# Turning cached keys with DRAM runs and a block transpose on DVE, one gather a step, and the head loop written out

## The chip, the cores and the metric

One core of a Trainium2 chip. Its engines are TensorE (PE, matrix products and transposes into PSUM; PEld are its weight loads), VectorE (DVE), ScalarE (ACT), GpSimd (POOL) and SyncE (SP, which only issues DMAs here). Each runs its own list of instructions, and semaphores order them. The metric is the device time of one execution in microseconds; the kernel before was run three times.

## The reference

Eight batches of 128 tokens, 512 features, all in float32. First a linear layer with a LoRA adapter chosen by batch, with a residual; then attention over a paged cache of 512 positions and the 128 new tokens, with a residual:

```
x = x + (x W^T + b + 2 (x A[adapter]) B[adapter])
q, k, v = x Wq^T, x Wk^T, x Wv^T        # 32 query heads, 8 key heads, D = 128
q, k = rope(rmsnorm(q)), rope(rmsnorm(k))
k_all = concat(k_cache[block_table], k)  # 16 pages of 32 positions + 128 new tokens
v_all = concat(v_cache[block_table], v)
scores = q k_all^T / sqrt(128); cached positions >= cache_seqlens are masked
x = x + softmax(scores) v_all Wo^T
```

Four query heads share a key head, so the attention falls into 8 groups (key heads) times 8 batches.

## The kernel before, in words

A **step** s = 8 g + b is one group g and one batch b, 64 in all. In a step PE does the scores of four query heads (128 queries x 640 keys), the projection of q, k and v for the next step, the output projection of the step before, the transposes of the probabilities, and the products with the values. Full precision is had from three reduced-precision products: each operand is split into a high part (a copy on ACT) and a low part (a subtraction on DVE, for weights and values partly on POOL); `split3` (L266) issues the three.

The order of work is written by hand, one list for each engine; there is no planner. In a step the lists are, as far as the change touches them:

- PE (`group`, L447): scores of head 0 and 1; `transpose_cache` (L373), four transposes of the cached keys of the next step into a PSUM bank; the projection of q; scores of heads 2 and 3; the projection of k and v; `project_out`; 16 transposes of the probabilities (L414), which wait for `prob_ready` of each head; transposes of q; then the products with the values.
- DVE (L834): `maximum` of head 0 (L788, scores plus mask, with the row maximum); the low split of the output before; `maximum` 1; `inverse` 0 (L799); `cache_lo` (L771), the low split of the cached keys; `inverse` 1; `maximum` 2 and 3; rope work; `inverse` 2 and 3; low splits of the probabilities.
- ACT (L617): `exp` 0; `cache_hi` (L556), the high split of the cached keys; `exp` 1; the copy of q and its four squares; `exp` 2 and 3; high splits.
- POOL (L974): `gather` of the step after the next, four indirect DMAs (L892) of 128 rows of 1 KB (a key and a value); `split_v`; `normalise` of heads 0 and 1 (L910); `rope_q1` (L926); `normalise` 2 and 3; `rms_of`; in batch 6 two weight splits (L932).
- SP (L302): for each group one load of its projection weights and one of its output weights.

The cached keys and values of two steps are held (`kv_raw`, two slots). Row indices stand in `idx`; at the end of each group POOL adds the distance to the next head. Group 0 and group 7 are written out, and groups 1 to 6 are a loop on each engine (`over_groups`, L250). `wait_apart` (L257) is a wait followed by an increment of a semaphore that nobody waits for.

The part ahead of step 0 does the linear layer of the eight batches, the rope tables, the masks, and the first splits. There POOL gathers the LoRA factors and the first pages, and SP loads inputs in the order of its list.

Of the kernel before, what the change touches and what calls it, by code (L numbers as in the profile page):

```python
# [40 lines left out]
CT = L // P  # L41
NT = CT + 1
# [17 lines left out]
def cond_resid_kernel(nc, x, xT, WT, bias, lora_A, lora_B, wqkv, wo, kv, ident, rope_rows, keys, ints, out):  # L60
    with ExitStack() as ctx:
# [29 lines left out]
        idx_f = sb("idx_f", [P, B * CT])  # L91
        idx = sb("idx", [P, B * CT], I32)
# [47 lines left out]
        h_b = sb("h_b", [R + 1, 4, P])  # L140
        b_two = sb("b_b", [R + 1, 2, HID])
        b_b = [b_two[:, 0], b_two[:, 1], rot[0:R + 1, 0:HID]]
        NB = len(b_b)
# [20 lines left out]

        ints_in = sem("ints_in")
# [15 lines left out]
        idx_step = sem("idx_step")  # L181
# [4 lines left out]
        idx_ready = sem("idx_ready")  # L186
        ones_ready = sem("ones_ready")
# [58 lines left out]
        apart = sem("apart")  # L246
# [10 lines left out]
        def wait_apart(eng, semaphore, value):  # L257

            eng.wait_ge(semaphore, value)
            eng.sem_inc(apart)  # L260

        def gathered(a, b):

            return (a - b) * (8 * CT) + (b // 2 + 1) * (16 * CT)
# [9 lines left out]
        def _(sp):  # L274
            for k in range(KT):
                sp.dma_start(lw[:, k], WT[:, k]).then_inc(lw_in[k], 16)
                if k == 0:
                    sp.dma_start(small_i[:], ints).then_inc(ints_in, 16)
# [23 lines left out]
            with sp.Fori(1, HK) as g:  # L302
                sp.wait_ge(wqkv_lo_pool, g * HALF_K)
                sp.wait_ge(wqkv_lo_dve, g * HALF_K)
                sp.dma_start(wqkv_raw[:], wqkv[bass.ds(g, 1)].rearrange("a p t n -> p (a t) n")).then_inc(wqkv_in, 16)
                sp.wait_ge(wo_lo_ready, g * REP)
                sp.dma_start(wo_raw[:], wo[bass.ds(g, 1)].rearrange("a p t n -> p (a t) n")).then_inc(wo_in, 16)
# [7 lines left out]
        def _(pe):  # L315
            def lora_h(b):
# [4 lines left out]
                if b == B - 1:  # L321
                    pe.wait_ge(kc_lo, 1)
# [720 lines left out]
```

## Time and profile before

| | |
|---|---|
| median of three runs | 1206.68 us |
| the three runs | 1206.68, 1218.66, 1206.05 us |
| the profiled execution, first to last instruction (span) | 1216.6 us |
| PE, DVE, POOL, ACT busy | 96%, 77%, 72%, 62% of the span |
| mean granted clock of PE | 0.992 of full |
| DMA | 64.41 MB, 53 GB/s on the mean |

The profile is of one execution; what lies around its span is not given, and the highest of the three runs is 2.1 us above the span. Busy shares are means over the span; what a change is worth is read from the timelines of one step and from the waits. In a timeline an instruction can begin before the one ahead of it ends, since PE and DVE are pipelined; the distance from start to start is what counts. In a row of a wait, the engine and tile that waited stand left of the arrow and what released it right of it.

### The profile page before, as it was taken

What the parts mean: (1) busy time and instruction counts of PE and PEld (TensorE: products, weight loads), DVE (VectorE), ACT (ScalarE), POOL (GpSimd) and SP (SyncE); (2) the same over time, 40 slices, a digit from 0 to 9 for tenths busy, and PEclk for the clock granted to TensorE, in tenths of its full rate; (3) what the DMA queues carried; (4) which work ended last, traced back from release to release, by engine and by line L of the source; (5) the groups of instructions that cost most, each with busy time, mean ns of one, the idle gap of its engine ahead of it and who ended that gap; (6) DMA issues with size and microseconds to landing.
All of it is one profiled execution on the core that took longest, in us unless ns stands there. A gap on an engine that the chain in (4) does not pass through costs nothing.

```text
span 1216.6 us, 22618 instructions
## 1 busy us (share of the span) xinstructions
PE 1170.3 (96%) x6864; PEld 1016.9 (84%) x6864; DVE 939.5 (77%) x2294; ACT 759.8 (62%) x2017; POOL 873.2 (72%) x957
## 2 busy tenths in 40 slices
PE   7889999999989999899999999899998999999997
PEld 5578888888878888788888888788887888888886
DVE  6678778877878778787787777787786878887875
ACT  3356666765756667566576567576665656766663
POOL 6677778777777778676786777777786776877752
PEclk9799999999999999999999999999998999999999
DMA  5231112111022002011122100210111210111100
GB/s 206 70 136 57 36 36 77 63 36 36 19 88 70 27 27 87 28 61 35 36 73 68 36 27 27 89 62 27 35 54 54 70 34 20 35 36 46 42 27 27
DMA packets 19783, 64.41 MB, mean 53 GB/s; under 512 B 5203, under 2 KB 5459, under 8 KB 17622
## 3 DMA queue, kind: packets, MB, share of 16 engines
q0 software_dynamic: 12800, 34.10, 9.4%
q1 hardware_dynamic: 6726, 28.58, 6.4%
q8 instruction: 67, 1.10, 0.4%
q14 instruction: 46, 0.38, 0.1%
q10 hardware_dynamic: 144, 0.26, 0.1%
HBM read 60.82 MB, written 2.10 MB: 52 GB/s over the span
## 4 chain that ended last, share of the span: by engine, by line
PE 88%; DVE 4%; issue 3%; POOL 3%; DMA 1%; ACT 1%; POOLq 0%; SPq 0%; DVEq 0%; ACTq 0%
PE ps_s L414 12%; PE ps_r L268 11%; PE ps_r L270 11%; PE ps_r L269 11%; PE ps_o L268 6%; PE ps_s L268 6%; PE ps_o L270 6%; PE ps_o L269 6%; PE ps_s L269 6%; PE ps_s L270 6%; PE ps_r L376 2%; PE ps_r L383 2%; DVE prob L788 1%; POOL prob L910 1%; DMA wqkv_raw<-wqkv 1%
## 5 line engine op out<-in xcount | busy, mean ns | idle before, releaser
L788 DVE CUSTOM_DVE_ANT_0 prob<-ps_s,mask 128x640 f32<-128x640 f32 x256 | 210.2, 821 | 200.4 <-PE ps_s L270 168.9
L910 POOL TENSOR_SCALAR prob<-prob,inv_sum 128x640 f32<-128x640 f32 x256 | 235.4, 927 | 175.6 <-DVE inv_sum L799 175.6
L892 POOL DMA_INDIRECT kv_raw<-kv,idx x256 | 258.0, 1008 | 94.2 <-issue 76.3
L570 ACT ACTIVATE prob<-prob,neg_max,rs 128x640 f32<-128x640 f32 x256 | 236.4, 924 | 136.3 <-DVE neg_max L794 124.2
L579 ACT ACTIVATE pT_hi<-ps_s 128x512 fp32r<-128x512 f32 x256 | 139.2, 598 | 132.6 <-PE ps_s L414 132.6
L414 PE MATMUL ps_s<-eye,prob 128*128 128x128 f32 x1280 | 173.7, 276 | 11.5 <-POOL prob L910 11.5
L414 PEld LDWEIGHTS ps_s<-eye,prob 128*128 128x128 f32 x1280 | 146.7, 141 | 43.3 <-POOL prob L910 25.4
L268 PE MATMUL ps_r<-wqkv_hi,x1T_hi 128*128 128x512 f32 (+1 forms) x512 | 179.6, 351 | 0.0
L270 PE MATMUL ps_r<-wqkv_hi,x1T_lo 128*128 128x512 f32 (+1 forms) x512 | 173.7, 339 | 0.0
L268 PE MATMUL ps_s<-kT_hi,qT_hi 128*128 128x320 f32 x512 | 159.6, 312 | 14.1 <-issue 13.0
L269 PE MATMUL ps_r<-wqkv_lo,x1T_hi 128*128 128x512 f32 (+1 forms) x512 | 173.2, 338 | 0.0
L674 DVE TENSOR_TENSOR pT_lo<-ps_s,pT_hi 128x512 fp32r<-128x512 f32 x256 | 164.1, 682 | 4.0 <-ACT pT_hi L579 1.8
L269 PE MATMUL ps_s<-kT_lo,qT_hi 128*128 128x320 f32 x512 | 158.9, 310 | 0.0
L270 PE MATMUL ps_s<-kT_hi,qT_lo 128*128 128x320 f32 x512 | 158.8, 310 | 0.0
L268 PEld LDWEIGHTS ps_s<-kT_hi,qT_hi 128*128 128x128 f32 x512 | 96.6, 189 | 22.5 <-issue 15.9
L268 PE MATMUL ps_o<-pT_hi,v_hi 128*128 128x512 f32 x256 | 112.0, 438 | 0.1
L583 ACT ACTIVATE oT_hi<-ps_o 128x512 fp32r<-128x512 f32 x64 | 38.2, 597 | 118.0 <-PE ps_o L270 118.0
L270 PEld LDWEIGHTS ps_r<-wqkv_hi,x1T_lo 128*128 128x128 f32 x512 | 96.7, 189 | 12.0
L269 PEld LDWEIGHTS ps_r<-wqkv_lo,x1T_hi 128*128 128x128 f32 x512 | 97.1, 190 | 8.9
L268 PEld LDWEIGHTS ps_r<-wqkv_hi,x1T_hi 128*128 128x128 f32 x512 | 97.2, 190 | 8.7
L268 PE MATMUL ps_r<-wo_hi,oT_hi 128*128 128x512 f32 x256 | 101.1, 395 | 1.4 <-DVE oT_lo L674 1.4
L269 PEld LDWEIGHTS ps_s<-kT_lo,qT_hi 128*128 128x128 f32 x512 | 96.9, 189 | 5.5
(159 smaller groups left out, 2697.7 us busy)
## 6 DMA issues: line engine op xcount, KB each, us to landing
wqkv_raw<-wqkv SPq DMA_DIRECT2D x8, 1536.0 KB, 6.9
wo_raw<-wo SPq DMA_DIRECT2D x8, 1024.0 KB, 4.8
kv_raw<-kv,idx POOLq DMA_INDIRECT x256, 2.8
out<-acc SPq DMA_DIRECT2D x8, 256.0 KB
wo_raw<-WT SPq DMA_DIRECT2D x4, 256.0 KB, 4.8
acc<-x SPq DMA_DIRECT2D x1, 1024.0 KB, 5.6
acc<-x SPq DMA_DIRECT2D x4, 256.0 KB, 3.5
acc<-xT SPq DMA_DIRECT2D x3, 256.0 KB, 5.8
```

Of the source, the lines that this page charges most:

```text
L268: pe.matmul(o, w_hi, m_hi, start=first, stop=False)
L269: pe.matmul(o, w_hi, m_lo, start=False, stop=False)
L270: return pe.matmul(o, w_lo, m_hi, start=False, stop=last)
L376: mm = pe.transpose(ps_r[:, MISC, t * P:(t + 1) * P], kv_raw[:, b % 2, t, 0:D], eye[:])
L414: mm = pe.transpose(ps_s[:, t % 4, h * P:(h + 1) * P], prob[:, h, t * P:(t + 1) * P], eye[:])
L570: nc.scalar.activation(prob[:, h], prob[:, h], ACT.Exp, scale=rs[:, b % 2, h:h + 1], bias=neg_max[:, h:h + 1], accum_out=row_sum[:, h:h + ...
L579: nc.scalar.activation(pT_tiles[t][0], ps_s[:, t % 4], ACT.Copy).then_inc(p_hi, 1)
L583: nc.scalar.activation(oT_hi[:], ps_o[:], ACT.Copy).then_inc(o_hi, 1)
L674: return v.tensor_tensor(dst, whole, hi.bitcast(F32), ALU.subtract)
L788: v.tensor_tensor_reduce(out=prob[:, h].rearrange("p (a n) -> p a n", a=2), in0=ps_s[:, 2 * (h % 2):2 * (h % 2) + 2, 0:NH], in1=mask[:, b] ...
L892: q.indirect_dma_start(out=kv_raw[:, b % 2, t], out_offset=None, in_=kv, in_offset=bass.IndirectOffsetOnAxis(ap=idx[:, n:n + 1], axis=0)). ...
L910: q.tensor_scalar(prob[:, h], prob[:, h], inv_sum[:, h:h + 1], 1.0, ALU.mult, ALU.mult).then_inc(prob_ready, 1)
```

## The change

The cached keys are no longer turned on PE. One gather a step now fetches, for each of the 128 partitions, four adjoining cache positions (a quad) of a page, 4 KB in one row, so that keys lie in another order over the partitions, the mask's positions are put in the same order, and the row indices of all groups are computed at the start. SP stores the gathered keys to a DRAM scratch and loads them back with four DMAs of 128-byte runs, so that DVE's block transpose (each 32x32 block on its own) yields the keys with features on the partitions. The turned keys lie in SBUF, where they were in PSUM; the splits read them there. A third step's pages are gathered ahead: the gather moves behind `rope_q1`. All groups are written out, the SP loop too, and the extra increments of `wait_apart` are gone. The LoRA factor buffers get four slots.

```diff
-        idx_f = sb("idx_f", [P, B * CT])
-        idx = sb("idx", [P, B * CT], I32)
+        idx_f = sb("idx_f", [P, B])
+        idx = sb("idx", [P, HK, B], I32)
+        k_blocks = sb("k_blocks", [P, L])
+        k_turned = sb("k_turned", [P, L])
...
+        key_pos = wo_raw[:, 0]
+        k_bounce = nc.dram_tensor("k_bounce", (2, P, CT, D), F32).ap()
+        kv_quads = kv.rearrange("(r t) n -> r (t n)", t=CT)
...
-        def over_groups(eng, group):
-
-            group(0, True, False)
-            with eng.Fori(1, HK - 1) as g:
-                group(g, False, False)
-            group(HK - 1, False, True)
...
+        def over_groups(group):
+
+            for g in range(HK):
+                group(g, g == 0, g == HK - 1)
+
+        def arrived(s):
+
+            return 16 * (s // 2 + 1)
...
+            def turn_pages(s):
+
+                slot = s % 2
+                sp.wait_ge(kv_in[slot], arrived(s))
+                sp.dma_start(k_bounce[slot], kv_raw[:, slot, :, 0:D]).then_inc(k_out[slot], 16)
+                sp.wait_ge(k_out[slot], arrived(s))
+                if s:
+                    sp.wait_ge(kcT_done, s)
+                blocks = k_bounce[slot].rearrange("(u r) t (i a) -> i (r t) u a", u=NPP, a=PSIZE)
+                for i in range(PGRP):
+                    sp.dma_start(k_blocks[i * PSIZE:(i + 1) * PSIZE].rearrange("p (u a) -> p u a", a=PSIZE), blocks[i]).then_inc(k_in, 16)
...
             for b in (EARLY, EARLY + 1):
                 sp.dma_start(xT_b[b], xT[b]).then_inc(xT_in[b], 16)
+            turn_pages(0)
             sp.wait_ge(angles_ready, 1)
...
+            turn_pages(1)
+            turn_pages(2)
             sp.wait_ge(lin_done, B)
             sp.dma_start(wo_raw[:], wo[0]).then_inc(wo_in, 16)
...
+            for s in range(HK * B - 3):
+                g, b = s // B, s % B
+                if g < HK - 1 and b == 0:
+                    sp.wait_ge(wqkv_lo_pool, (g + 1) * HALF_K)
+                    sp.wait_ge(wqkv_lo_dve, (g + 1) * HALF_K)
+                    sp.dma_start(wqkv_raw[:], wqkv[g + 1]).then_inc(wqkv_in, 16)
+                if g < HK - 1 and b == 2:
+                    sp.wait_ge(wo_lo_ready, (g + 1) * REP)
+                    sp.dma_start(wo_raw[:], wo[g + 1]).then_inc(wo_in, 16)
+                turn_pages(s + 3)
...
-            def transpose_cache(a, b):
-                pe.wait_ge(kv_in[b % 2], gathered(a, b))
-                for t in range(CT):
-                    mm = pe.transpose(ps_r[:, MISC, t * P:(t + 1) * P], kv_raw[:, b % 2, t, 0:D], eye[:])
-                mm.then_inc(kcT_done, 1)
...
-                        transpose_cache(s + 1, bn)
                         project_q(bn, g + 1 if bn == 0 else None)
...
-                        if project_next:
-                            pe.wait_ge(kc_lo, s + 2)
                         project_out()
...
-                nc.scalar.activation(kT_hi[:, b % 2, 0:L], ps_r[:, MISC], ACT.Copy).then_inc(kc_hi, 1)
+                nc.scalar.activation(kT_hi[:, b % 2, 0:L], k_turned[:], ACT.Copy).then_inc(kc_hi, 1)
...
+            def quad_pages():
+
+                pages = table_f.rearrange("p (b t) -> p b t", t=CT)
+                v.tensor_tensor(table_diff[:], pages[:, :, 1:CT], pages[:, :, 0:CT - 1], ALU.subtract).then_inc(quad_step, 1)
+                for t in range(1, CT):
+                    v.tensor_scalar(quad_ge[:, t - 1:t], part_in_page, float(t * QUADS), None, ALU.is_ge).then_inc(quad_step, 1)
+                dve.wait_ge(quad_step, CT)
+                for t in range(1, CT):
...
+                v.tensor_scalar(idx_f[:], idx_f[:], float(QUADS), quad[:], ALU.mult, ALU.add).then_inc(quad_step, 1)
+                dve.wait_ge(quad_step, 3 * CT - 1)
+                v.tensor_copy(idx[:, 0], idx_f[:]).then_inc(kv_idx_ready, 1)
...
+            v.tensor_scalar(b_idx[:], adapter_f, float(R), part, ALU.mult, ALU.add).then_inc(idx_ready, 1)
+            quad_pages()
...
+                if batches[0] == 0:
+                    dve.wait_ge(keys_in, 16)
+                    for t in range(CT):
+                        v.tensor_copy(key_pos[:, t * P:(t + 1) * P].rearrange("p (i t r) -> p i t r", i=PGRP, t=CT),
+                                      key_t.rearrange("p (t i r q) -> p t i r q", t=CT, i=PGRP, q=CT)[:, :, :, :, t]).then_inc(pos_permuted, 1)
...
+            def transpose_cache(a, b):
+
+                dve.wait_ge(k_in, PGRP * 16 * (a + 1))
+                if a:
+                    dve.wait_ge(kc_lo, a)
+                v.transpose(k_turned[:].rearrange("p (t u r) -> p u r t", t=CT, u=CT * CT),
+                            k_blocks[:].rearrange("p (u r t) -> p u r t", u=CT * CT, t=CT)).then_inc(kcT_done, 1)
...
-                low(kT_lo[:, b % 2, 0:L], ps_r[:, MISC], kT_hi[:, b % 2, 0:L]).then_inc(kc_lo, 1)
+                low(kT_lo[:, b % 2, 0:L], k_turned[:], kT_hi[:, b % 2, 0:L]).then_inc(kc_lo, 1)
...
-                wait_apart(dve, scores_done, s * REP + h + 1)
+                dve.wait_ge(scores_done, s * REP + h + 1)
...
+                if b == B - 4:
+                    transpose_cache(0, 0)
...
                     maximum(s, b, 0)
                     if finish_before:
                         split_o(s - 1)
+                    if project_next:
+                        transpose_cache(s + 1, bn)
                     maximum(s, b, 1)
...
-            def gather(b):
-
-                for t in range(CT):
-                    n = b * CT + t
-                    q.indirect_dma_start(out=kv_raw[:, b % 2, t], out_offset=None, in_=kv,
-                                         in_offset=bass.IndirectOffsetOnAxis(ap=idx[:, n:n + 1], axis=0)).then_inc(kv_in[b % 2], 16)
+            def gather(s):
+
+                q.indirect_dma_start(out=kv_raw[:, s % 2].rearrange("p t n -> p (t n)"), out_offset=None, in_=kv_quads,
+                                     in_offset=bass.IndirectOffsetOnAxis(ap=idx[:, s // B, s % B:s % B + 1], axis=0)).then_inc(kv_in[s % 2], 16)
...
+            pool.wait_ge(k_out[0], 16)
+            pool.wait_ge(vc_ready, 2)
+            gather(2)
...
                     if project_next:
                         rope_q1(s + 1, bn)
+                    if gather_next:
+                        if s == 0:
+                            pool.wait_ge(idx_step, HK - 1)
+                        pool.wait_ge(k_out[(s + 1) % 2], arrived(s + 1))
+                        pool.wait_ge(vc_ready, (s + 2) * 2)
+                        gather(s + 3)
                     normalise(s, 2)
```

## Rows read from the trace of the kernel before

**Rows 1.** The page: engine busy us, share of span, instructions.
```profile
PE 1170.3 (96%) x6864; PEld 1016.9 (84%) x6864; DVE 939.5 (77%) x2294; ACT 759.8 (62%) x2017; POOL 873.2 (72%) x957
```
**Rows 2.** Timeline of PE, one step: start us, us, engine line op tiles, count.
```profile
605.04 0.60 PE L376 MATMUL ps_r<-eye,kv_raw 128*128 128x128 f32 x4
605.72 0.39 PE L269 MATMUL ps_r<-wqkv_lo,x1T_hi 128*128 128x512 f32 x1
605.95 0.40 PE L270 MATMUL ps_r<-wqkv_hi,x1T_lo 128*128 128x512 f32 x1
...
614.25 2.08 PE L414 MATMUL ps_s<-eye,prob 128*128 128x128 f32 x16
616.17 0.60 PE L383 MATMUL ps_r<-eye,rot 128*128 128x128 f32 x4
```
**Rows 3.** Waits: total us, times, longest; whole span, then 246 to 333 us.
```profile
PE ps_s L268 <- issue: 13.0, 5, 2.8
...
PEld ps_s L414 <- POOL prob L910: 1.0, 5, 0.2
```
**Rows 4.** Timeline of PE at a repeat of the group loop, and in the step before it.
```profile
631.61 0.38 PE L414 MATMUL ps_s<-eye,prob 128*128 128x128 f32 x2
635.06 0.60 PE L383 MATMUL ps_r<-eye,rot 128*128 128x128 f32 x4
...
639.31 0.39 PE L270 MATMUL ps_o<-pT_hi,v_lo 128*128 128x512 f32 x1
642.35 0.41 PE L268 MATMUL ps_s<-kT_hi,qT_hi 128*128 128x320 f32 x1 [2.65 <-issue]
```
**Rows 5.** Timeline of POOL in that long step (batch 7).
```profile
625.99 0.64 POOL L903 TENSOR_SCALAR v_hi<-kv_raw 128x512 fp32r<-128x512 f32 x1
```
**Rows 6.** Timeline of DVE in the step of rows 2; brackets: idle before, releaser.
```profile
606.11 0.81 DVE L788 CUSTOM_DVE_ANT_0 prob<-ps_s,mask 128x640 f32<-128x640 f32 x1
608.26 0.17 DVE L799 RECIPROCAL inv_sum<-row_sum 128x1 f32<-128x1 f32 x1 [0.41 <-ACT prob L570]
609.52 0.82 DVE L788 CUSTOM_DVE_ANT_0 prob<-ps_s,mask 128x640 f32<-128x640 f32 x1 [1.09 <-PE ps_s L270]
```
**Rows 7.** Timeline of ACT in the same step.
```profile
608.48 0.60 ACT L538 ACTIVATE qk<-ps_r 128x512 f32<-128x512 f32 x1 [0.25 <-PE ps_r L270]
610.64 0.93 ACT L570 ACTIVATE prob<-prob,neg_max,rs 128x640 f32<-128x640 f32 x1 [0.24 <-DVE neg_max L794]
```
**Rows 8.** Timeline of POOL in the same step.
```profile
604.92 0.95 POOL L892 DMA_INDIRECT kv_raw<-kv,idx  x1 [0.30 <-issue]
609.45 1.31 POOL L926 TENSOR_TENSOR rot<-qk,cos_q 128x512 f32<-128x512 f32 x1
612.67 1.97 POOL L910 TENSOR_SCALAR prob<-prob,inv_sum 128x640 f32<-128x640 f32 x2 [1.91 <-DVE inv_sum L799]
```
**Rows 9.** Groups by line and shape: count, busy us, mean ns, idle before.
```profile
L708 DVE TENSOR_SCALAR prob<-prob 128x512 f32<-128x512 f32 x2 | 0.9, 426 | 0.1
L674 DVE TENSOR_TENSOR pT_lo<-prob,pT_hi 128x512 fp32r<-128x512 f32 x1 | 1.7, 1745 | 0.0
L763 DVE TENSOR_TENSOR rot<-qk,sin_k 128x64 f32<-128x64 f32 x64 | 46.4, 724 | 0.0
```
**Rows 10.** DMA queues: packets, MB, share of 16 engines; whole span, then 16.5 to 19.2 us.
```profile
q0 software_dynamic: 12800, 34.10, 9.4%
q1 hardware_dynamic: 6726, 28.58, 6.4%
...
q0 software_dynamic: 64, 0.07, 7.1%
```
**Rows 11.** DMA to landing: KB, median us; then one issue on SP (timeline).
```profile
kv_raw<-kv,idx POOLq DMA_INDIRECT x256, 2.8
...
4.15 0.43 SPq L281 DMA_DIRECT2D eye<-ident  x1
```
**Rows 12.** Timeline of POOL at the start: first gather for step 1.
```profile
64.29 1.12 POOL L892 DMA_INDIRECT kv_raw<-kv,idx  x1 [0.30 <-issue]
```

More of the change, by code:

```diff
@@ L41 @@
 CT = L // P
+QUADS = PSIZE // CT
+PGRP = P // PSIZE
 NT = CT + 1
@@ L139, in cond_resid_kernel @@
         b_idx = sb("b_idx", [P, B], I32)
[L140 to L143, printed above, removed]
+        NB = 4
+        h_all = sb("h_all", [P, P])
+        b_all = sb("b_all", [P, HID])
+        h_b = [h_all[slot * PSIZE:slot * PSIZE + R + 1] for slot in range(NB)]
+        b_b = [b_all[slot * PSIZE:slot * PSIZE + R + 1] for slot in range(NB)]
         lw, lw_hi, lw_lo = wo_raw, wo_hi, wo_lo
@@ L186, in cond_resid_kernel @@
         idx_ready = sem("idx_ready")
+        quad_step = sem("quad_step")
+        kv_idx_ready = sem("kv_idx_ready")
+        idx_step = sem("idx_step")
+        pos_permuted = sem("pos_permuted")
         ones_ready = sem("ones_ready")
@@ L347, in lora_out @@
                 pe.wait_ge(h_ready, b + 1)
-                pe.matmul(lin_bank[b], h_b[:, b % 4], b_b[b % NB], start=False, stop=True).then_inc(lin_done, 1)
+                pe.matmul(lin_bank[b], h_b[b % NB], b_b[b % NB], start=False, stop=True).then_inc(lin_done, 1)
             def transpose_x1(b):
@@ L489, in group @@
                             pe.wait_ge(acc_done, s)
-                        else:
-                            pe.wait_ge(kc_lo, s + 2)
                         transpose_k(s + 1)
@@ L494, in group @@
                         times_v(s, b, t)
-            over_groups(pe, group)
+            over_groups(group)
             pe.wait_ge(o_lo, HK * B)
@@ L655, in group @@
                         split_wqkv(g + 1, (2, 3))
-            over_groups(act, group)
+            over_groups(group)
             split_o(HK * B - 1)
@@ L684, in _ @@
             then(v.tensor_scalar(a_idx[:], adapter_f, float(P), part, ALU.mult, ALU.add))
-            then(v.tensor_scalar(b_idx[:], adapter_f, float(R), part, ALU.mult, ALU.add))
-            then(v.tensor_scalar(idx_f[:], table_f, float(PSIZE), part_in_page, ALU.mult, ALU.add))
-            v.tensor_copy(idx[:], idx_f[:]).then_inc(idx_ready, 1)
+            v.tensor_scalar(b_idx[:], adapter_f, float(R), part, ALU.mult, ALU.add).then_inc(idx_ready, 1)
+            quad_pages()
             split_xT(0)
@@ L712, in masks @@
             def masks(batches):
[L714 removed]
+                if batches[0] == 0:
+                    dve.wait_ge(keys_in, 16)
+                    for t in range(CT):
+                        v.tensor_copy(key_pos[:, t * P:(t + 1) * P].rearrange("p (i t r) -> p i t r", i=PGRP, t=CT),
+                                      key_t.rearrange("p (t i r q) -> p i t r q", t=CT, i=PGRP, q=CT)[:, :, :, :, t]).then_inc(pos_permuted, 1)
+                    dve.wait_ge(pos_permuted, CT)
                 for b in batches:
[L716 removed]
+                    then(v.tensor_scalar(mask[:, b, 0:L], key_pos, seq_f[:, b:b + 1], MASKED, ALU.is_ge, ALU.mult))
                 then(v.memset(mask[:, batches[0]:batches[-1] + 1, L:NKEY], 0.0))
@@ L877, in group @@
                         split_wqkv(g + 1)
-            over_groups(dve, group)
+            over_groups(group)
             split_o(HK * B - 1)
@@ L949, in _ @@
                 gather_B(b)
+            pool.wait_ge(kv_idx_ready, 1)
             gather(0)
+            for g in range(1, HK):
+                q.tensor_scalar(idx[:, g], idx_f[:], float(g * PAGES * QUADS), 1.0, ALU.add, ALU.mult).then_inc(idx_step, 1)
             pool.wait_ge(consts_in, 32)
@@ L977, in group @@
                     project_next = not (last and b == B - 1)
-                    gather_next = not (last and b >= B - 2)
-                    bn, bg = (b + 1) % B, (b + 2) % B
-                    if gather_next:
-                        if bg == 0:
-                            wait_apart(pool, kv_in[bn % 2], gathered(s + 1, bn))
-                            q.tensor_scalar(idx_f[:], idx_f[:], float(PAGES * PSIZE), 1.0, ALU.add, ALU.mult).then_inc(idx_step, 1)
-                            wait_apart(pool, idx_step, g * 2 + 1)
-                            q.tensor_copy(idx[:], idx_f[:]).then_inc(idx_step, 1)
-                            pool.wait_ge(idx_step, g * 2 + 2)
-                        pool.wait_ge(kcT_done, s + 1)
-                        wait_apart(pool, vc_ready, (s + 1) * 2)
-                        gather(bg)
+                    gather_next = not (last and b >= B - 3)
+                    bn = (b + 1) % B
                     if project_next:
@@ L1004, in group @@
                         split_wqkv(g + 1)
-            over_groups(pool, group)
+            over_groups(group)
 def kernel(**inputs):
```

41 lines of the change are left out of this document (16 added, 25 removed).

## The prediction

> **What bounds the kernel now.** The page first: TensorE (PE) is busy 96% of the span and no other engine over 77% [rows 1]. A mean hides stages, so PE's timeline of one step comes next [rows 2]. A step is one (group, batch) pair. From step to step PE's same instruction comes back after 17.36 us, 614.25 to 631.61 [rows 2, 4], with hardly a hole: the 16 transposes of the probabilities start at 614.25 and the next kind follows at 616.17, 1.92 later [rows 2]. In those 1.92 lies one wait of 0.2 for POOL's last normalise; over five steps it comes five times, 1.0 in all [rows 3]. So PE sets the pace, and one chain (scores, maximum, exp, inverse, normalise) ends 0.2 us behind it. Two larger holes are seen in the waits and around 640 us. At each of the five repeats of the group loop PE stands between 639.31 and 642.35, and nothing the trace shows is awaited [rows 3, 4]. In the step of batch 7 the stretch from the first transpose to the next kind lasts 635.06 - 631.61 = 3.45 us instead of 1.92 [rows 4], because POOL has split weights and then issued four gathers, and reaches the value split only at 625.99 [rows 5]. There are seven such steps, one at each group's end.
>
> **The change, part by part.**
>
> *Four PE transposes a step go.* From the first of them at 605.04 to the second projection matmul at 605.72 pass 0.68 us [rows 2]; without them the first projection matmul would stand at 605.04 and the second 0.23 later, the usual distance (605.72 to 605.95), so 0.45 a step. The 63 in the loop are 28 us, if nothing else is late.
>
> *DVE gets a block transpose T between maximum 0 and maximum 1.* The trace has none. Bounds from rows of 128x512 on DVE: 0.43 (the fastest) and 1.75 (one that stood against POOL) [rows 9]. I take 0.65: the maximum takes 0.81 for 640 columns [rows 6], which is 0.65 for 512, and POOL reads nothing beside it at that time. What is queued behind it: maximum 1 moves from 606.11 to 606.76, exp 1 with it, inverse 1 from 608.26 to 608.9. Maximum 2 started at 609.52, when its scores came, after idle times of 0.41 and 1.09 [rows 6]. Its scores now come 0.45 earlier, at 609.07, so the slack of 1.50 less 0.45 less 0.65 is still 0.4, and maximum 2 keeps up with PE. The high split on ACT and the low split on DVE read the turned keys from SBUF instead of PSUM; I cost that at nothing within the 0.4 (rival A is where it isn't).
>
> *ACT* had 0.25 and 0.24 of idle time in this stretch [rows 7]. Exp 1 ends 0.65 later, the copy and squares of q follow it at once, and exp 2 starts at about 610.75 against 610.64. That is 0.55 late against PE's new time, but inverse 2 stands behind maximum 3 and rope work on DVE, both of which move with PE, and comes near 611.9, 0.4 earlier than before.
>
> *POOL: one gather instead of four, and later.* A gather costs 0.30 + 0.95 = 1.25 us [rows 8]; three fewer free 3.75 us early in the step, where POOL then only waits. The one left now stands behind the second normalise and the q rotation, where POOL idled 1.91 us [rows 8]. The second normalise follows inverse 1 and so ends 0.6 later, near 610.05; rotation 1.31; gather 1.25: POOL is free at 612.6. The gather also waits for the store of two steps earlier and for the value split of this step, both long done by then. Behind it stand normalise 2 and 3, and behind those PE. They took 1.97 from 612.67, to 614.64; from 612.6 they end at 614.2 (0.8 each, if DVE doesn't hold them) to 614.55, and I take the middle. PE wants them 0.45 earlier, so its wait grows from 0.2 to 0.36, and a step falls from 17.36 to 17.07. **63 x 0.29 = 18 us**, between 28 (nothing given back) and a loss (the rivals).
>
> *The loop written out.* Five gaps of 3.04 less the usual 0.23 are 14.0 us; the waits give 13.0 over the five [rows 3, 4]. Groups 0 and 7 are straight code already, and no such gap stands before their steps. **14 us.** The increments taken off the waits of DVE and POOL I cost at nothing: none of these waits ends the chain by itself. Lowest 0, highest 14.
>
> *Batch 7.* Without the four gathers, 5.0 us, POOL can split values from 621.0, not 625.99 [rows 5, 8]; that is more than the 1.53 lost. DVE's weight split will meet POOL's value split there, so I keep 1.2 of 1.53. **7 x 1.2 = 8 us.**
>
> *The DMA path.* Each step now stores 256 KB in 512-byte runs and loads it as 2048 runs of 128 bytes, four DMAs on SP. SP waits there for the gather, the store and the previous transpose; queued behind these waits are the next weight loads, needed six steps later. The load starts when DVE has turned the previous step's keys and is wanted one step later: 17.07 less four issues of 0.43 and a landing of 2.8 [rows 11] leave 12.5 us to move it. The nearest row, mixed small runs and completions, has 7.1% of 16 engines over 2.7 us for 64 packets, 48 ns each [rows 10]; 128 runs an engine would take 6 us. The other end is the gather queue's mean, 9.4% of 16 x 1216.6 us over 12800, 143 ns [rows 10]: 18 us, more than the step. I take the first: its packets are nearer in size. Cost nothing, with the far end a rival.
>
> *The start.* Ten more small index operations on DVE (about 2.5 us) lie ahead of PE's first product, but the way to step 0 runs over POOL's gathers and the first weight load. POOL has two gathers fewer there (2.6 us). Against it, SP's wait for the first gather holds two early loads behind it (mask positions and one x tile), four small copies permute the mask positions on DVE, and key turn 1 of step 0 waits for a gather that was issued from 64.29 on [rows 12], a store and a load: 1.1 + 2.8 + 0.4 + 2.8 + 1.7 + 2.8, about 76. That holds maximum 1 of step 0 some 3 us, in a step that lost as much to four gathers before (3 x 1.25). Net -2 us: the 2.6 with something given back, between -6 (both savings, nothing held) and +5 (the hold in full on top of the index steps).
>
> **Sum.** 18 + 14 + 8 + 2 = 42 us. The profiled execution's span is 1216.6 us, and 42 less is 1174.6. It lies 9.9 above the median of the runs (1206.68), and PE's clock was not at its full level in all of it, which a median run need not share; none of the terms rests on such a stretch. So the 42 us come off the median: **1164 us**.
>
> **Rivals.**
>
> *A. The chain of exps takes the gain back.* The low split of the cached keys now has both inputs in SBUF. Such a DVE operation at 128x64 takes 724 ns beside POOL's normalise [rows 9], nearly what the maximum takes for ten times the columns. If it waits for one normalise, or T is near 1.75, or the gather runs long, everything behind maximum 2 is 0.6 to 0.9 late, PE waits about 0.8 to 1.0, and a step takes 17.36 to 17.7. Time 1182 to 1204. For: DVE keeps only 0.4 us of slack. Against: by the times above the split comes right behind inverse 0, the very release that POOL's normalise must first receive. The Trainium skill (SBUF — State Buffer, Who interferes with whom) says that a DVE instruction with two SBUF inputs and a GpSimd instruction that reads SBUF shut each other out for a whole instruction. By that rule the 724 ns are a wait for POOL, as read here, and a lost start costs a full normalise.
>
> *B. Nothing is given back.* Normalise 3 keeps PE's pace: 28 + 14 + 11 + 4 = 57, 1150 us. For: the wait was the same 0.2 in steps with different neighbours; against: POOL's later gather.
>
> *C. The small-run load is late (slower).* Place: DVE ahead of maximum 1. Four issues (1.7), 128 runs an engine and a landing (2.8) must fit in a step. All 42 us are spent when a step takes 17.07 + 42/63 = 17.74, that is at 13.2/128 = 103 ns a run; at 143 the step is 22.8 and the time 1164 + 63 x 5.7, about 1525. Midway, at 19 us a step, 1286. For: only the mean row. Against: the 48 ns row. The Trainium skill (VectorE: DVE Perf Modes, The three transpose paths) warns that a plain DMA that turns data by its strides is 19 times slower than the crossbar's transpose when the innermost destination stride is large. At 19 times queue q1's mean price for 256 KB (0.7 us on 16 engines [rows 10]) a step would be 18.1 and the time about 1230; here the last 128 bytes are contiguous on both sides, and no run shows such a stride.
>
> *D. The loop's gaps come back as code loading,* so that part does not do what it says: 1178 us. Against: groups 0 and 7.
>
> **Numbers.** Forecast 0.48 (its own range 1154 to 1177), A 0.22, B 0.12, C 0.10, D 0.08. Within 1% is 1194.6 to 1218.7, about what a measurement can tell. Faster: forecast, B, D and nearly half of A, 0.78. Same: the rest of A, 0.12. Slower: C, 0.10. The range 1148 to 1200 leaves out C and the top of A.
>
> **What would show it.** Right: PE's step at 17.0 to 17.1, its wait for normalise at 0.3 to 0.5, no gap at group borders, batch 7 within 0.4 of the others, the new DVE operation at 0.6 to 0.7, the loads landing within 10 us. Wrong: a wait on the key loads ahead of DVE's transpose (C), a low split above 1 us or POOL free after 613 (A), PE gaps with no releaser (D), step 0 later than before (the start).

## The result, and the profile after

The changed kernel takes **1196.45 us** (median of four runs, 1194.99 to 1198.26). The kernel before, run beside it, took 1211.14 (1206.05 to 1218.66). The ratio is 0.9843, with a 95% interval of 0.9803 to 0.9883. The sign was forecast, the size was not: 15 us came where 42 were summed up, and 1164 was the number. The gain is clear of the noise, but under 2%. Over all its runs the kernel before shows times of 1205 to 1210 us and of 1214 to 1221 us, at mean granted clocks of 0.996 to 1.000 and of 0.989 to 0.994 where the clock is on record, so its median moves by several microseconds from one set of runs to the next.

The profiled execution's span fell from 1216.6 to 1196.2 us. Part 1 of the page of the kernel after (compare [rows 1]):

```profile
PE 1145.3 (96%) x6608; PEld 990.3 (83%) x6608; DVE 998.0 (83%) x2372; ACT 750.7 (63%) x2017; POOL 690.5 (58%) x758
```

PE has 25 us less to do, POOL 183 us less, DVE 59 us more. To see where the time went, take one PE instruction that comes once a step, the first matmul of the fourth of its five products with the values (the only one that reads `oT_hi` and `v_hi`), and measure from start to start (here from the timeline of PE of the kernel after; the marks of steps 25, 26 and 31 to 33):

```profile
527.92 0.39 PE L277 MATMUL ps_o<-oT_hi,v_hi 128*128 128x512 f32 x1
545.12 0.39 PE L277 MATMUL ps_o<-oT_hi,v_hi 128*128 128x512 f32 x1
...
631.68 0.39 PE L277 MATMUL ps_o<-oT_hi,v_hi 128*128 128x512 f32 x1
648.88 0.40 PE L277 MATMUL ps_o<-oT_hi,v_hi 128*128 128x512 f32 x1
667.31 0.39 PE L277 MATMUL ps_o<-oT_hi,v_hi 128*128 128x512 f32 x1
```

An ordinary step is 17.20 us (545.12 - 527.92). From group 3 to group 4 it is 17.20 too (648.88 - 631.68), so the gap of [rows 4] is gone. But the step of batch 1 is 18.43 (667.31 - 648.88), and it was an ordinary one before. Medians over the groups, both kernels measured by this mark:

| step | before | after | after less before, all groups |
|---|---|---|---|
| ordinary | 17.35 | 17.20 | 63 x -0.15 = -9.5 |
| batch 0 after a repeat of the loop | 20.05 to 20.38, one 23.13 | 17.20 | -17.1 beyond the ordinary |
| batch 7 | 18.90 | 17.76 | 7 x -0.99 = -6.9 beyond the ordinary |
| batch 1 | 17.35 | 18.42 | 8 x +1.22 = +9.8 beyond the ordinary |
| first mark | 88.22 | 91.40 | +3.2 |

With 0.7 at the end that makes -19.8 of the 20.4.

Why an ordinary step lost so little is read on DVE. The timeline of DVE of the kernel after, one step (answering [rows 6]; brackets: idle before, and the releaser):

```profile
599.31 0.82 DVE L831 CUSTOM_DVE_ANT_0 prob<-ps_s,mask 128x640 f32<-128x640 f32 x1 [2.26 <-PE ps_s L279]
...
600.90 1.11 DVE L811 STREAM_TRANSPOSE k_turned<-k_blocks 128x512 f32<-128x512 f32 x1
601.86 0.80 DVE L831 CUSTOM_DVE_ANT_0 prob<-ps_s,mask 128x640 f32<-128x640 f32 x1
...
604.01 0.16 DVE L842 RECIPROCAL inv_sum<-row_sum 128x1 f32<-128x1 f32 x1 [0.42 <-ACT prob L584]
604.09 0.81 DVE L831 CUSTOM_DVE_ANT_0 prob<-ps_s,mask 128x640 f32<-128x640 f32 x1
```

The transpose takes 1.11 us, and 0.96 pass from its start to that of the second maximum (601.86 - 600.90). Before, the third maximum found an idle DVE (1.09 of waiting, [rows 6]); now it starts at 604.09 with no wait of its own, as DVE comes from inverse 1. Note also the 2.26 us in which DVE waits ahead of the first maximum: that becomes the lever in the experiments. The end of this chain is POOL's normalise, and PE waits for it; from the waits of the kernel after (total us, times, longest):

```profile
PEld ps_s L434 <- POOL prob L955: 43.2, 79, 0.9
...
PE ps_s L434 <- POOL prob L955: 25.1, 72, 0.7
```

and the first of the two rows in the kernel before, its long steps of batch 7 included:

```profile
PEld ps_s L414 <- POOL prob L910: 25.4, 72, 1.4
```

Batch 1 has two low splits of the output weights on DVE. The timeline of DVE of the kernel after, batch 1:

```profile
515.70 1.27 DVE L688 TENSOR_TENSOR wo_lo<-wo_raw,wo_hi 128x512 fp32r<-128x512 f32 x2
516.89 1.21 DVE L688 TENSOR_TENSOR kT_lo<-k_turned,kT_hi 128x512 fp32r<-128x512 f32 x1
518.02 0.15 DVE L842 RECIPROCAL inv_sum<-row_sum 128x1 f32<-128x1 f32 x1
518.09 0.80 DVE L831 CUSTOM_DVE_ANT_0 prob<-ps_s,mask 128x640 f32<-128x640 f32 x1
```

and of POOL at that time:

```profile
515.88 1.68 POOL L955 TENSOR_SCALAR prob<-prob,inv_sum 128x640 f32<-128x640 f32 x1 [2.73 <-DVE inv_sum L842]
```

The low split of the keys takes 1.21 us here and 0.67 in an ordinary step, and POOL's normalise 1.68, where its least is 0.80. Each seems to hold the other: the normalise begins beside `wo_lo` and ends at 517.56, when `kT_lo` can go. Then everything behind is late by more than a microsecond.

The DMA path cost nothing in the steps, with one exception. From the waits of DVE of the kernel after:

```profile
DVE k_turned L811 <- DMA k_blocks<-k_bounce: 3.9, 1, 3.9
```

One wait in 64, in step 0, and PE stands there as well (timeline of PE of the kernel after):

```profile
77.03 0.64 PE L277 MATMUL ps_s<-kT_hi,qT_hi 128*128 128x320 f32 x1 [3.96 <-DVE row_max L831]
```

### The profile page after: what moved, and what is told of

Same layout as the page of the kernel before. It is cut to its first block, busy times and chain, and to the rows that moved or that the text cites. A ratio compares the mean times of both kernels' runs of the same rounds, so it can differ in the third digit from the quotient of the medians.

```text
span 1196.2 us, 19654 instructions
## 1 busy us (share of the span) xinstructions
PE 1145.3 (96%) x6608; PEld 990.3 (83%) x6608; DVE 998.0 (83%) x2372; ACT 750.7 (63%) x2017; POOL 690.5 (58%) x758
## 3 DMA queue, kind: packets, MB, share of 16 engines
q1 hardware_dynamic: 175688, 62.15, 20.4%
## 4 chain that ended last, share of the span: by engine, by line
PE 35%; POOL 29%; DVE 24%; issue 7%; DMA 2%; ACT 1%; SPq 0%; DVEq 0%; POOLq 0%; ACTq 0%
POOL prob L955 17%; PE ps_s L434 10%; DVE prob L831 8%; POOL rot L971 6%; PE ps_o L277 6%; PE ps_o L279 6%; PE ps_o L278 6%; POOL kv_raw L937 6%; DVE k_turned L811 5%; DVE oT_lo L688 4%; PE ps_r L403 2%; DVE pT_lo L688 2%; DVE wqkv_lo L688 2%; PE ps_s L279 1%; PE ps_s L277 1%
## 5 line engine op out<-in xcount | busy, mean ns | idle before, releaser
L831 DVE CUSTOM_DVE_ANT_0 prob<-ps_s,mask 128x640 f32<-128x640 f32 x256 | 207.6, 811 | 117.2 <-PE ps_s L279 117.1
L434 PE MATMUL ps_s<-eye,prob 128*128 128x128 f32 x1280 | 177.8, 276 | 25.3 <-POOL prob L955 25.1
L948 POOL TENSOR_SCALAR v_hi<-kv_raw 128x512 fp32r<-128x512 f32 x64 | 41.6, 651 | 235.9 <-PE ps_o L279 234.6
L277 PE MATMUL ps_r<-wqkv_hi,x1T_hi 128*128 128x512 f32 (+1 forms) x512 | 174.6, 341 | 0.0
```

What stands on the lines that cost most here:

```text
L277: pe.matmul(o, w_hi, m_hi, start=first, stop=False)
L434: mm = pe.transpose(ps_s[:, t % 4, h * P:(h + 1) * P], prob[:, h, t * P:(t + 1) * P], eye[:])
L831: v.tensor_tensor_reduce(out=prob[:, h].rearrange("p (a n) -> p a n", a=2), in0=ps_s[:, 2 * (h % 2):2 * (h % 2) + 2, 0:NH], in1=mask[:, b] ...
```

## Experiments

All times are medians of four runs; the ratio is to the kernel before, run beside each group of kernels (medians there 1216.6 to 1216.7). Steps are measured by the mark above.

### The kernel before with only the loop written out

```diff
-            group(0, True, False)
-            with eng.Fori(1, HK - 1) as g:
-                group(g, False, False)
-            group(HK - 1, False, True)
+            for g in range(HK):
+                group(g, g == 0, g == HK - 1)
```

> The kernel before with its four head loops (PE, ACT, DVE, POOL) written out and nothing else; SP keeps its loop. My sum gave this part 14 us. Theory: the five gaps of 2.8 us at the repeats go and nothing comes in their place, every ordinary step stays at 17.35 us and batch 7 at 18.9: 1192 to 1196 us against 1207 to 1211. Rival D (the gaps come back as code loading, there or elsewhere): 1200 us or more, with gaps of 2 us or more on PE in some b=0 steps.

Measured: 1201.51 us, ratio 0.9885 (0.9827 to 0.9943), some 14 us. Ordinary steps 17.35, batch 7 18.95, batch 0 17.35 in every group. The time is above my band, and would fit rival D by its number, but the kernel before was itself at 1216.6 in this set; what decides is the steps, and none of them has a gap. The term of 14 us stands and rival D falls.

### The cached keys turned on PE again

```diff
+            def transpose_cache(a, b):
+                pe.wait_ge(kv_in[b % 2], arrived(a))
+                for t in range(CT):
+                    mm = pe.transpose(ps_r[:, MISC, t * P:(t + 1) * P], kv_raw[:, b % 2, t, 0:D], eye[:])
+                mm.then_inc(kcT_done, 1)
...
-                turn_pages(s + 3)
...
-                low(kT_lo[:, b % 2, 0:L], k_turned[:], kT_hi[:, b % 2, 0:L]).then_inc(kc_lo, 1)
+                low(kT_lo[:, b % 2, 0:L], ps_r[:, MISC], kT_hi[:, b % 2, 0:L]).then_inc(kc_lo, 1)
```

> The changed kernel with one part undone: the cached keys are turned on PE again, from the one gather's rows (no scratch in DRAM, no block transpose on DVE, the copies to kT_hi and kT_lo read PSUM). Theory: DVE's 1.11 us ahead of maximum 1 and the two-SBUF-input kT_lo are what took the gain back; without them b=1 falls from 18.42 to about 17.35 us (8 x 1.07 = 8.6 us), batch 7 to about 17.4, step 0 no longer waits for the scratch (3 us), and ordinary steps stand at the 17.35 us of the kernel before (45 x +0.15 = 7 us lost): 1183 to 1192 us, under the changed kernel's 1196. Rival 1 (POOL's gather ahead of normalise 2 is what holds the chain): b=1 stays above 18 us and ordinary steps at 17.2 or more with POOL named in PE's waits, 1194 to 1205. Rival 2 (turning off PE is worth the predicted 0.29 a step and something else took it): ordinary steps of 17.5 us or more.

Measured: **1179.54 us**, ratio 0.9705 (0.9649 to 0.9762), which is below the lower end of the theory's band and 17 us under the changed kernel. Ordinary steps 17.21, batch 1 17.21, batch 7 17.20, first mark 83.25. So what is left of the change, one gather a step and the loop written out above all, is worth more than the whole; turning the keys on DVE took 17 us back. Batch 7 gains 1.75 against the kernel with only the loop written out (18.95 against 17.20): POOL no longer issues four gathers ahead of the value split. Ordinary steps are at 17.21 and not at the 17.35 I expected, 0.14 less. What that is, the traces tell. PE's first product of the third head's scores and DVE's maximum of them, in one ordinary step of the kernel with only the loop written out, and POOL's normalise later in the same step:

```profile
567.32 0.31 PE L266 MATMUL ps_s<-kT_hi,qT_hi 128*128 128x320 f32 x1
568.55 0.82 DVE L786 CUSTOM_DVE_ANT_0 prob<-ps_s,mask 128x640 f32<-128x640 f32 x1 [1.09 <-PE ps_s L268]
571.92 1.74 POOL L908 TENSOR_SCALAR prob<-prob,inv_sum 128x640 f32<-128x640 f32 x2 [1.55 <-DVE inv_sum L797]
```

and the first two in the same step of this kernel:

```profile
554.35 0.31 PE L277 MATMUL ps_s<-kT_hi,qT_hi 128*128 128x320 f32 x1
555.44 0.82 DVE L821 CUSTOM_DVE_ANT_0 prob<-ps_s,mask 128x640 f32<-128x640 f32 x1 [0.97 <-PE ps_s L279]
```

The maximum comes 1.23 us behind the product there and 1.09 here, while the product itself starts 6.39 us behind the mark in both. Between the wait and the maximum stood the increment of `wait_apart`, which the change took off, and this 0.14 is the 0.14 of the step. The gathers have no visible part in it: POOL stood idle for 1.55 us ahead of that normalise and waited for DVE. No run takes off the increments alone. In ordinary steps PE shows no wait any more, so 17.21 is PE's own time with its four transposes.

### The block transpose ahead of the first maximum

```diff
+                    if project_next and s:
+                        transpose_cache(s + 1, bn)
                     maximum(s, b, 0)
                     if finish_before:
                         split_o(s - 1)
-                    if project_next:
+                    if not s:
                         transpose_cache(s + 1, bn)
                     maximum(s, b, 1)
```

> The changed kernel with DVE's block transpose moved ahead of maximum 0 (from step 1 on), into the 2.3 us in which DVE waits for the first scores. Theory: the transpose between maximum 0 and maximum 1 pushes the chain of exps by what its 1.11 us is over the slack; ahead of maximum 0 it is covered, so ordinary steps fall from 17.20 to 17.0-17.1 us (45 x 0.1 to 0.2 = 5 to 9 us), b=1 by up to 1 us each (0 to 8 us), batch 7 little: 1180 to 1191 us. Rival (POOL's gather and its normalises hold the chain, not DVE): within 2 us of 1196, steps still 17.2.

Measured: **1166.99 us**, ratio 0.9600 (0.9544 to 0.9656), 29 us under the changed kernel for one line moved (2.7 of them lie ahead of the first mark, 88.68 against 91.40, in a step that the move leaves as it was). Ordinary steps 16.74, batch 1 17.47, batch 7 17.76. I had expected 0.1 to 0.2 a step; it is 0.46. The timeline of DVE of this kernel:

```profile
682.58 1.09 DVE L811 STREAM_TRANSPOSE k_turned<-k_blocks 128x512 f32<-128x512 f32 x1
684.92 0.82 DVE L831 CUSTOM_DVE_ANT_0 prob<-ps_s,mask 128x640 f32<-128x640 f32 x1 [1.24 <-PE ps_s L279]
...
689.36 0.83 DVE L831 CUSTOM_DVE_ANT_0 prob<-ps_s,mask 128x640 f32<-128x640 f32 x1 [0.53 <-PE ps_s L279]
```

The transpose is as long as before, but in the hole: 1.24 us of waiting are left behind it, and the third maximum waits for PE again (0.53). PE has no wait in ordinary steps. Now the balance of a step is complete: 16.74 is PE's own time; its four transposes are 0.47 (17.21 - 16.74); PE's wait in the kernel before was 0.14 (17.35 - 17.21); the wait behind DVE's transpose was 0.46 (17.20 - 16.74). The change removed 0.47 and 0.14 and put 0.46 in their place: -0.15.

### wo's low splits of batch 1 on POOL

```diff
-                    if b == 1:
-                        split_wo(g, (2, 3))
                     if project_next:
                         cache_lo(s + 1, bn)
...
+                    if b == 1:
+                        split_wo(g, (2, 3))
                     normalise(s, 0)
```

> The changed kernel with the two low splits of wo at batch 1 (2.5 us on DVE, after inverse 0) moved to POOL, behind its split of v and ahead of normalise 0, where POOL waits 2.7 us in an ordinary step. Theory: in batch 1 normalise 0 is held by wo_lo on DVE and kT_lo on DVE by normalise 0 (each reads two operands or the row from SBUF), so maximum 2 comes 1.4 us late; without wo_lo there kT_lo falls from 1.21 to about 0.67 us in that step, b=1 from 18.42 to 17.2-17.6 us, all other steps as they are: 8 x 0.8 to 1.2 = 6 to 10 us, 1186 to 1190 us. Rival (batch 1 is long by the transpose alone, or POOL's later normalise 0 costs what DVE saves): b=1 18.0 us or more, 1193 us or more.

Measured: **1186.89 us**, ratio 0.9758 (0.9700 to 0.9815). Batch 1 17.22, all others as in the changed kernel: 8 x 1.20 = 9.6 us. DVE of this kernel, batch 1:

```profile
649.99 0.67 DVE L688 TENSOR_TENSOR kT_lo<-k_turned,kT_hi 128x512 fp32r<-128x512 f32 x1
```

and POOL:

```profile
647.39 2.56 POOL L980 TENSOR_TENSOR wo_lo<-wo_raw,wo_hi 128x512 fp32r<-128x512 f32 x2
650.17 1.97 POOL L953 TENSOR_SCALAR prob<-prob,inv_sum 128x640 f32<-128x640 f32 x2 [0.22 <-DVE inv_sum L842]
```

`kT_lo` is 0.67 again, and POOL has the weights done 0.22 us before the first normalise. The run takes away DVE's 1.19 us of `wo_lo` and the mutual hold at once, so it shows that they are the 1.2 us together, not how these divide.

### The block transpose without strides

```diff
-                v.transpose(k_turned[:].rearrange("p (t u r) -> p u r t", t=CT, u=CT * CT),
-                            k_blocks[:].rearrange("p (u r t) -> p u r t", u=CT * CT, t=CT)).then_inc(kcT_done, 1)
+                v.transpose(k_turned[:], k_blocks[:]).then_inc(kcT_done, 1)
...
-                    mm = pe.transpose(ps_s[:, t % 4, h * P:(h + 1) * P], prob[:, h, t * P:(t + 1) * P], eye[:])
+                    cols = prob[:, h, 0:L].rearrange("p (n t) -> p t n", t=CT)[:, t] if t < CT else prob[:, h, L:NKEY]
+                    mm = pe.transpose(ps_s[:, t % 4, h * P:(h + 1) * P], cols, eye[:])
```

> The changed kernel with DVE's block transpose read and written in rows without strides; the order of the keys that comes out of it is made good by PE, which reads every fourth column of the probabilities in its transposes, and by the order of positions in the mask. It asks why the transpose takes 1.11 us where I took 0.65. Theory 1 (the strides cost it): the transpose falls to 0.55-0.70 us and ordinary steps from 17.20 to 16.75-16.95 us, since 0.46 us of a step is the wait for the chain behind it: 1174 to 1186 us. Theory 2 (1.11 us is what this operation takes for 128x512 of four bytes): it stays at 1.05-1.11 us and steps at 17.20: 1194 to 1199 us. PE's strided reads could add time to its transposes of the probabilities (0.27 us each now); that would be seen in their own row.

Measured: 1185.96 us, ratio 0.9750 (0.9713 to 0.9786). The instructions on the tile k_turned, of this kernel (count, then shortest, median and longest in ns, first and last start):

```profile
L811 DVE STREAM_TRANSPOSE k_turned<-k_blocks x64: 697/701/711, 49.1 to 1147.2; 128x512 f32<-128x512 f32 x64
```

and of the kernel after:

```profile
L811 DVE STREAM_TRANSPOSE k_turned<-k_blocks x64: 1049/1104/1111, 49.1 to 1158.3; 128x512 f32<-128x512 f32 x64
```

The strides are 0.40 of the 1.10 us: theory 1. My 0.65 was near what the operation takes on rows without strides, 0.70. The Trainium skill (SBUF — State Buffer, Door 1: The DMA port swizzle) says that SBUF has lines of 16 bytes and that each access that crosses to a new line pays. The trace agrees: the transpose that wrote neighbouring elements 512 bytes apart was 1.6 times as long.

Ordinary steps are 17.05, above the 16.75 to 16.95 of theory 1. PE's own transposes of the probabilities, which now read every fourth column, a stride of 16 bytes, became slower. From the instructions on the tile prob of this kernel:

```profile
L435 PE MATMUL ps_s<-eye,prob x1280: 270/283/387, 84.4 to 1173.6; 128*128 128x128 f32 x183
```

and of the kernel after:

```profile
L434 PE MATMUL ps_s<-eye,prob x1280: 270/273/329, 86.1 to 1184.8; 128*128 128x128 f32 x183
```

The median goes from 273 to 283 ns. Which part of the 17.05 is PE and which still the chain, the run without strides further below tells apart.

### The gather behind the value split

```diff
+                    if gather_next:
...
+                        gather(s + 3)
                     normalise(s, 0)
                     normalise(s, 1)
                     if project_next:
                         rope_q1(s + 1, bn)
-                    if gather_next:
...
-                        gather(s + 3)
                     normalise(s, 2)
```

> The changed kernel with POOL's gather issued right behind its split of v, where POOL waits 2.7 us for normalise 0, instead of between rope and normalise 2. Theory (the chain behind DVE's transpose sets normalise 2, which waits for the inverse from DVE and not for the gather): ordinary steps stay within 0.05 us of 17.20, total 1193 to 1199 us. Rival (the gather's 1.1 us ahead of normalise 2 is the 0.46 us wait of PE): ordinary steps fall to 16.75-16.95 us, total 1174 to 1184 us.

Measured: 1196.03 us, ratio 0.9839 (0.9804 to 0.9874). Ordinary steps 17.16, batch 1 18.37: 0.04 a step, and the total does not move. The wait stays as well, in the waits of this kernel:

```profile
PEld ps_s L434 <- POOL prob L955: 40.3, 79, 0.9
```

POOL's normalise 2 and 3 now start 0.5 us earlier in the step, as no gather stands ahead of them, but take 2.16 us together instead of 1.68 and end within 0.04 of where they did. The gather's place was not the cause.

### Four things moved

```diff
+        def pool_share(g):
+
+            return HALF_K + 1 if g else HALF_K
...
-                for k in range(HALF_K):
+                for k in range(pool_share(g)):
                     pool.wait_ge(wqkv_hi_ready, g * KT + k + 1)
...
+                    if project_next and s:
+                        transpose_cache(s + 1, bn)
                     maximum(s, b, 0)
...
+                        if not s:
+                            transpose_cache(1, bn)
                         split_vnew(s + 1, bn)
```

The splits of wo go to POOL as above.

> The changed kernel with four things moved: the block transpose ahead of maximum 0 (1167 us alone), wo's two low splits at batch 1 from DVE to POOL, one more of the four low splits of the next group's wqkv (batch 6) from DVE to POOL, and in step 0 the transpose behind the fourth inverse, so that the first exps don't wait for the scratch. Theory (all that the change lost is DVE's time ahead of a maximum): every step comes to PE's own 16.74 us, which saves 8 x 0.72 = 5.8 us at batch 1 and 7 x 1.02 = 7.1 us at batch 7, and the start loses the 3 to 4 us wait: 1148 to 1153 us. Rival (POOL, with 2.4 us more at batch 1 and 1.8 us more at batch 6, becomes late itself): batch 1 and 7 keep 0.5 us or more over 16.74, 1156 to 1166 us.

Measured: **1153.35 us**, ratio **0.9485** (0.9451 to 0.9520), the fastest kernel of the study: 63 us under the kernel before of its set (1216.67) and 43 under the changed one. The theory's band ended at 1153. Ordinary steps 16.74, batch 7 16.75, batch 1 17.02 (19.30 in the first group), first mark 84.56. So 2.3 of the 6.8 us that the first mark gains against the changed kernel are lost again in step 1. Batch 1 keeps 0.28, about half of the least that the rival asked for: `kT_lo` takes 1.45 there beside POOL. Part 1 of its page:

```profile
PE 1127.1 (98%) x6608; PEld 986.9 (86%) x6608; DVE 986.4 (86%) x2349; ACT 752.3 (65%) x2017; POOL 742.5 (64%) x781
```

### The same without strides

> The kernel with the four moves (1153 us, ordinary steps 16.74 us) with the transpose without strides and PE's reads of every fourth column of the probabilities. In the kernel with strideless transposes alone, DVE's transpose fell from 1.10 to 0.70 us and ordinary steps to 17.05 us with no wait shown on PE. Theory (its 17.05 us is then PE's own time: strided reads cost the 20 transposes of the probabilities 0.3 us a step together): here, with the transpose covered anyway, steps go up from 16.74 to 17.0-17.1 us, 1168 to 1176 us. Rival (PE reads strided columns at no cost, and the 17.05 us was still the chain behind DVE): steps stay at 16.74 us, 1150 to 1155 us.

The edit is the strideless transpose above, in the kernel with the four moves. Measured: 1171.52 us, ratio 0.9645 (0.9601 to 0.9690). The total is in the theory's band, but not for its reason alone. Ordinary steps are 16.93: PE's strided reads cost 0.19 a step, not 0.3, so of the 17.05 of the changed kernel without strides 0.12 (17.05 - 16.93) was still the chain. The rest is batch 7, 17.92 against 16.75. DVE of this kernel, batch 7:

```profile
598.92 2.57 DVE L701 TENSOR_TENSOR wqkv_lo<-wqkv_raw,wqkv_hi 128x768 fp32r<-128x768 f32 x1 [0.75 <-ACT wqkv_hi L534]
```

and the same of the kernel with strides:

```profile
591.29 0.96 DVE L700 TENSOR_TENSOR wqkv_lo<-wqkv_raw,wqkv_hi 128x768 fp32r<-128x768 f32 x1 [0.62 <-ACT wqkv_hi L533]
```

The same subtraction takes 2.57 or 0.96 us, while POOL does its own three of the same kind. The Trainium skill (SBUF — State Buffer, Who interferes with whom) says that a DVE instruction with two SBUF inputs and a GpSimd instruction that reads SBUF exclude each other, and that whoever issues first has the port for the whole instruction. The trace agrees in the lengths, 1.61 us more here, and 0.54 more for `kT_lo` in batch 1 of the changed kernel. Why the race goes the other way in this kernel was not tried.

### The loads from the scratch issued twice

```diff
+        k_again = nc.dram_tensor("k_again", (P, L), F32).ap()
...
+                for i in range(PGRP):
+                    sp.dma_start(k_again[i * PSIZE:(i + 1) * PSIZE].rearrange("p (u a) -> p u a", a=PSIZE), blocks[i]).then_inc(k_in, 16)
```

> The kernel with the transpose ahead of maximum 0 (1167 us), with every set of 128-byte-run loads from the scratch issued twice: once into another scratch in DRAM, then as before into SBUF, and DVE waits for both. My sum cost the DMA path at nothing. Theory (the turned pages arrive two steps ahead, so twice the load is hidden as well): steps stay within 0.05 us of 16.74, 17.47 at batch 1 and 17.76 at batch 7; only step 0, which waits for the scratch, is up to 3 us longer: 1166 to 1172 us. Rival C (the small runs fill the queues or DVE waits for them): steps of 17.2 us or more, 1190 us or more.

Measured: 1169.89 us, ratio 0.9635 (0.9591 to 0.9679). Steps 16.74, 17.48 and 17.75; the first mark is 3.3 later (92.02 against 88.68), a little over the 3 allowed for step 0. DMA issues of this kernel (KB each, us to landing):

```profile
k_again<-k_bounce SPq DMA_DIRECT2D x256, 64.0 KB, 2.6
k_blocks<-k_bounce SPq DMA_DIRECT2D x256, 64.0 KB, 2.4
```

Twice the loads are hidden too, so rival C falls with room to spare.

## Why the prediction was wrong

It failed in the size of the gain. Step by step, in its own order:

- **PE's four transposes, 0.45 a step.** Measured 0.47 (17.21 - 16.74).
- **The block transpose T and the slack for it. This step failed.** The prediction's "slack of 1.50 less 0.45 less 0.65 is still 0.4" was wrong in two of its terms. T was priced by the maximum's time per column, which reads and writes along rows; T ran in strides and took 1.10, within the bounds of 0.43 to 1.75, and 0.96 from start to start. And 0.41 of the 1.50 is DVE's wait for exp 1, which moves with maximum 1: it was no slack and is still there, 0.42 at 604.01. What was free is the wait ahead of the third maximum, 0.53 once the scores come earlier and the increment is gone (the line at 689.36), and 0.96 does not fit in it. The third maximum comes 4.78 us behind the first (604.09 - 599.31), against 4.44 with the transpose moved ahead (689.36 - 684.92), so it is 0.34 late, and PE's wait for normalise came to 0.46 instead of 0.36. The 0.65 was near the strideless 0.70, with which the third maximum is on time, 4.44 behind the first.
- **The increments at nothing. This term was wrong too.** The prediction read PE's wait as 0.2 in [rows 3], left it in place as a floor, and cost the increments taken off the waits at nothing, since none of these waits ends the chain by itself. The one ahead of the third maximum stood in the chain that ends with PE's wait: by the rows of the run with the keys on PE, 0.14 a step, some 9 us over 63 steps, and all of that wait. With the chain covered, none is left. So the ordinary step was misjudged in opposite directions: a T of 0.65 would have left about 0.12 of wait (the strideless run's 17.05 less 16.93), a step near 16.9 instead of 17.07. The two do not cancel: the measured 17.20 makes 9.5 us of the 18.
- **Batch 1. Missed altogether.** The prediction followed one ordinary step. It did not look at the steps that carry extra DVE work, though [rows 6] had shown where DVE's slack of 1.09 lies, and `wo_lo` uses it in batch 1. Rival A named the mechanism that hits there, the low split with both inputs in SBUF beside a normalise, but put it in every step; it is a part of the 9.8 us that batch 1 costs in eight steps, and how large a part, beside the 1.19 of `wo_lo` itself, no run tells.
- **The loop, 14 us.** Measured 14 by itself. In the profiled execution it came to 17.1, since one of the five steps was 23.13 long.
- **Batch 7, 1.2 each.** Measured 0.99 beyond the ordinary steps. Without DVE's transpose the change is worth 1.75 there, 0.14 of it that of every step; with it, behind DVE's weight split, the step stands at 17.76 and gives 0.56 (17.76 - 17.20) back.
- **The DMA path at nothing.** Held in the steps, even doubled.
- **The start, -2 us.** It became +3.2, inside the bounds of -6 to +5. The hold of the second maximum was foreseen at about 76 us (the transpose began at 75.26) but set off against the gathers saved. With the keys on PE the first mark is at 83.25, 5.0 earlier than before; the hold and what follows it are the other 8.2. Not all of that is the change's: with the same step 0, the kernel with the transpose moved has its first mark at 88.68; its hold is 3.25 instead of 3.96, and its granted clock from 77 to 83 us 0.85 instead of 0.50.

The four terms that missed (18 against 9.5, 8 against 6.9, 2 against -3.2, nothing against -9.8) are 24.6 us. Less the 3.1 that the loop gave beyond its term, and with 0.7 at the end, that is 22.2 against the 21.6 us by which the spans fell short (42 - 20.4). By the medians beside each other it is 27. The forecast time had a second, smaller lean: the 42 came off 1206.68, near the bottom of what the kernel before showed in its later runs (medians 1211 to 1217). Rival A's time (1182 to 1204) was met; its price of 17.36 to 17.7 in every step was not. That 1196 lies within 1148 to 1200, which takes in most of that rival, owes much to luck: no rival had the long transpose in a slack that was not there, the increments, or batch 1.

## What to carry to other kernels

Moving work from a full engine to one with idle time pays only if the work goes into that engine's idle time: the same transpose in the same kernel was worth 29 us more one maximum earlier. Count as slack only the idle time that does not move with the work you add: a wait for something that you delay is not free. Price an operation with strides by rows with strides, or take the far bound. An instruction between a wait and the work behind it costs its time whenever the chain runs through that wait. And follow each kind of step, not the ordinary one alone: the steps with extra work are those whose slack is already spent.

## What the runs showed that I had not expected

- A block transpose of 128x512 float32 on DVE takes 0.70 us along rows and 1.10 when neighbouring elements go 512 bytes apart; PE's reads at a stride of 16 bytes, in 16 of a step's 20 transposes of the probabilities, add 0.19 us to the step.
- Taking one semaphore increment from between DVE's wait for the scores and its maximum brought the maximum 0.14 us forward (1.23 against 1.09 us behind PE's product).
- A hole on PE can cost twice. After the gap in the step of 23.13 us the granted clock fell to its lower level, 0.50 of 2.4 GHz (the kernel before, windows; columns are busy us and count of PE, PEld, DVE, ACT, POOL, then clock, DMA share, GB/s):

```profile
924.60:928.60 4.00, 1.54 (x7) 0.92 (x5) 0.29 (x2) 0.60 (x1) 3.29 (x4) 0.94 0.41 113
928.60:932.60 4.00, 3.73 (x14) 3.70 (x15) 1.54 (x4) 0.46 (x1) 1.28 (x1) 0.50 0.11 31
932.60:936.60 4.00, 4.00 (x16) 3.30 (x15) 2.00 (x7) 2.05 (x5) 1.60 (x2) 0.70 0.02 4
```

The same is seen in the kernel after, behind the 3.96 us of step 0:

```profile
77.00:83.00 6.00, 5.97 (x22) 5.65 (x23) 5.33 (x19) 5.20 (x19) 5.38 (x6) 0.50 0.37 56
```

The other four gaps at repeats of the loop, of the same length, show 1.00 in the windows behind them, so what decides it stays open.
